# Two-layer attention and expert kernel: attention segments reordered batch-outermost, keys projected two segments ahead, values projected for two head pairs

### What does this kernel compute?

```python
x = x + attention(layernorm(x), ctx)      # layer 0
x = x + experts(layernorm(x))
x = x + attention(layernorm(x), ctx)      # layer 1
x = x + experts(layernorm(x))

def attention(x, context):                # x (4,512,256), context (4,1024,192)
    q = (x @ wq).reshape(B, Sq, 16, 64).transpose(0, 2, 1, 3)
    k = (context @ wk).reshape(B, Skv, 16, 64).transpose(0, 2, 1, 3)
    v = (context @ wv).reshape(B, Skv, 16, 64).transpose(0, 2, 1, 3)
    attn = softmax(einsum('bhid,bhjd->bhij', q, k) * 64 ** -0.5)
    out = einsum('bhij,bhjd->bhid', attn, v)
    return out.transpose(0, 2, 1, 3).reshape(B, Sq, 1024) @ wo + bo
```

### What was edited?

The batches become the outer order and the head pairs the inner one, and all 32 segments are written out. Only the split context of two batches is held (the norm phase prepares one, attention the others). Keys are projected two segments ahead, between `score` 1 and `score` 2; queries stand right behind the transposes; values are projected for two head pairs at once, 256 columns wide, half of them in each of two segments, between the `qk` parts. `pv` goes behind each `score` and no longer in front of it, 3, 0, 3 and 2 tiles of it, and the sums (`total`) are at the end of the same segment. The output product becomes three fp32r products of split operands. The low part of the weights moves from VectorE to GpSimd, the high part of the queries from ScalarE to VectorE, and the bias from GpSimd to VectorE.

```diff
-                        def segment(hp, b, first=False, ahead=True):      # TensorE
-                            if ahead:
-                                keys("K0", hp, b + 1)
-                            transpose_max(hp, b, first)
-                            if not first:
-                                total(hp, b - 1)
-                            qk(hp, b, 0)
-                            qk(hp, b, 1)
-                            if ahead:
-                                keys("K1", hp, b + 1)
-                            qk(hp, b, 2)
-                            if ahead:
-                                queries(hp, b + 1)
-                            qk(hp, b, 3)
-                            qk(hp, b, 4)
-                            if not first:
-                                output(hp, b - 1, 0)
-                            qk(hp, b, 5)
-                            if not first:
-                                output(hp, b - 1, 1, ahead)
-                            qk(hp, b, 6)
-                            qk(hp, b, 7)
+                        def segment(i):
+                            pair, n = i // 2 + 1, i % 2 * 2
+                            transpose_max(i)
+                            if i + 1 < SEGMENTS:
+                                queries(i + 1)
+                            for p in range(3):
+                                qk(i, p)
+                            if pair < PAIRS:
+                                project_values(pair, n)
+                            qk(i, 3)
+                            qk(i, 4)
+                            if pair < PAIRS:
+                                project_values(pair, n + 1)
+                            qk(i, 5)
+                            qk(i, 6)
+                            if i > 0:
+                                output(i - 1, 0)
+                            qk(i, 7)
+                            if i > 0:
+                                output(i - 1, 1)
+                            FILL = ((0, 1, 2), (), (3, 4, 5), (6, 7))
                             for qt in range(QT):
-                                pv(hp, b, 2 * qt, first)
-                                pv(hp, b, 2 * qt + 1, first)
-                                if ahead:
-                                    score(hp, b + 1, qt)
-                                    project_values(VALUES[qt], hp, b + 1, not first)
+                                if i + 1 < SEGMENTS:
+                                    score(i + 1, qt)
+                                for kv in FILL[qt]:
+                                    pv(i, kv)
+                                if qt == 1 and i + 2 < SEGMENTS:
+                                    for half in range(2):
+                                        keys(i + 2, half)
+                            total(i)
...
-                                nc.tensor.matmul(both, ctx_hi[:, keys_of], w_split[:, :, WV[0]], start=True, stop=False)
-                                nc.tensor.matmul(both, ctx_hl[:, keys_of], w_split[:, :, WV[1]], start=False, stop=False)
-                                last = nc.tensor.matmul(both[:, 0, :], ctx_lo[:, keys_of], w_hi[:, WV[0]], start=False, stop=True)
+                            for t in range(2):
...
+                                last = split_product(dst[:, t * 2 * P:(t + 1) * 2 * P],
+                                                     [(hi, wv[:, 0, WV[0]]), (hi, wv[:, 1, WV[0]]), (lo, wv[:, 0, WV[0]]),
+                                                      (hl, wv[:, 0, WV[1]]), (hl, wv[:, 1, WV[1]])])
...
-                                last = nc.tensor.matmul(bank(PLACE[f"OUT{half}"])[:, n * DIM:(n + 1) * DIM],
-                                                        o_sb[:, t * P:(t + 1) * P], wo_sb[:, :], start=True, stop=True)
+                                last = split_product(bank(PLACE[f"OUT{half}"])[:, t * DIM:(t + 1) * DIM],
+                                                     [(o_hi[:, rows], w_hi), (o_hi[:, rows], w_lo), (o_lo[:, rows], w_hi)])
...
                         def score(i, qt):                                 # TensorE
                             if qt > 0:
                                 pe.wait_ge(sem["max"], QT * i + qt)
                             else:
...
+                                if i > 0:
+                                    pe.wait_ge(sem["exp"], 8 * i)
...
+                        def segment(i):                                   # VectorE
+                            if i + 1 < SEGMENTS:
+                                low_keys(i + 1, 1)
+                            if i > 0:
+                                normalise(i - 1)
+                                low_output(i - 1)
+                            if i + 1 < SEGMENTS:
+                                high_queries(i + 1)
+                                low_queries(i + 1)
+                            if i > 0:
+                                add_output(i - 1)
+                            if i + 1 < SEGMENTS:
+                                for qt in range(QT):
+                                    maximum(i + 1, qt)
+                                    if qt == 2 and i + 2 < SEGMENTS:
+                                        low_keys(i + 2, 0)
...
+                        def segment(i):                                   # ScalarE
+                            pair, n = i // 2 + 1, i % 2 * 2
+                            max_rows(i)
+                            for p in range(3):
+                                exps(i, p)
+                            if i > 0:
+                                high_output(i - 1)
+                            exps(i, 3)
+                            if pair < PAIRS:
+                                values(pair, n)
+                            exps(i, 4)
+                            exps(i, 5)
+                            if pair < PAIRS:
+                                values(pair, n + 1)
+                            exps(i, 6)
+                            exps(i, 7)
+                            if i + 2 < SEGMENTS:
+                                for half in range(2):
+                                    high_keys(i + 2, half)
...
-            NCH = 2 * BATCH                                               # norm phase: pieces of context split
+            NCH = 2
```

More of the change, by code:

```diff
@@ L22 @@
 KVT = SKV // P
-WCOL = (KD + 4) * P
+WCOL = (KD + 2) * P + DIM
+VCOL = 4 * P
 MCOL = 2 * KD * P + DIM
@@ L183, in _ @@
                                 .then_inc(sem["hi"], 1)
-                            if source is not None and early + g < NCH:
-                                context(early + g)
+                            if source is not None and g < NCH:
+                                context(g)
                     @block.tensor
@@ L309, in half_of, with prepares @@
+                    def half_of(n):
                         return slice(n * BANK, (n + 1) * BANK)
[L311 to L317, removed]
+                    def prepares(i):
+                        return i // HP * 2 + i % HP if i % HP < 2 and (i // HP < BATCH - 1 or again) else None
@@ new lines, in _ @@
+                        load_weights(0)
+                        load_values(0)
+                        sp.dma_start(bias_sb, bias.partition_broadcast(P)).then_inc(sem["bias"], 16)
+                        load_weights(1)
+                        load_values(1)
+                        copy_keys(0)
+                        copy_queries(0)
+                        load_weights(2)
+                        copy_keys(1)
+                        load_weights(3)
+                        for i in range(SEGMENTS):
+                            segment(i)
@@ L357, in _ @@
                         pool.wait_ge(sem["one"], 4)
+                        low_weights(0)
                         nc.gpsimd.memset(row_max[:, :, :], 0.0).then_inc(sem["one"], 1)
[L359 to L373, removed]
@@ L375, in _ @@
-                        run(pool, segment)
+                        low_weights(1)
+                        low_values(0)
+                        low_weights(2)
+                        for i in range(SEGMENTS):
+                            segment(i)
                     @block.scalar
                     def _(act):
-                        def split_weights(hp, cols, done):
-                            act.wait_ge(sem["raw"], hp * 16 + 16)
-                            nc.scalar.activation(w_hi[:, cols], raw[:, cols], ACT.Copy).then_inc(sem[done], 1)
@@ L434, in _, with high_output @@
-                        split_weights(0, KQ, "whi")
-                        split_weights(0, VV, "whiv")
-                        for piece in LOWS:
-                            high(piece, 0, 0)
-                        for piece in VALUES:
-                            values(piece, 0, 0)
-                        run(act, segment)
+                        def high_output(i):
+                            act.wait_ge(sem["norm"], i + 1)
```

(138 more changed lines are left out.)

433 lines of the change are left out of this document (204 added, 229 removed).

### What does the profiler show before the change?

One profiled execution on the slowest core, in us unless ns is written; L12 is line 12 of the kernel. 1 busy time (PEld: TensorE's weight loads), 2 busy tenths in 40 slices (PEclk: granted clock), 3 DMA queues, 4 the chain that ended last, 5 costly groups with the idle time before them and its releaser, 6 DMA issues. The chain is left out here.

```text
span 2851.0 us, 40294 instructions
## 1 busy us (share of the span) xinstructions
PE 2647.2 (93%) x13254; PEld 1814.1 (64%) x13254; DVE 1999.4 (70%) x2552; ACT 1290.9 (45%) x1891; POOL 1336.2 (47%) x1054
## 2 busy tenths in 40 slices
PE   3999999999999879999999689999999999996895
PEld 2556565656565468888888555656565656554785
DVE  5677677777676567777777657677777767764795
ACT  3545454545454333333333344545454545443394
POOL 4665656565656501111111145656666565652245
PEclk9999999999999989999999789999999999997997
DMA  3111111111111020000000010111111101103312
GB/s 109 39 30 33 30 29 33 37 26 35 35 24 33 16 67 22 24 26 22 22 28 17 10 39 23 41 29 33 29 36 27 40 22 38 27 23 116 121 50 86
DMA packets 48850, 108.85 MB, mean 38 GB/s; under 512 B 7200, under 2 KB 22432, under 8 KB 47776
## 3 DMA queue, kind: packets, MB, share of 16 engines
q1 hardware_dynamic: 43952, 101.01, 12.5%
q0 software_dynamic: 1536, 4.20, 0.5%
q10 hardware_dynamic: 3312, 3.02, 0.3%
HBM read 47.64 MB, written 10.22 MB: 20 GB/s over the span
## 5 line engine op out<-in xcount | busy, mean ns | idle before, releaser
L372 POOL TENSOR_TENSOR L1a_psums<-L1a_psums,L1a_probs 128x512 f32<-128x512 f32 x384 | 481.3, 1302 | 50.0 <-ACT L1a_probs L407 50.0
L372 POOL TENSOR_TENSOR L0a_psums<-L0a_psums,L0a_probs 128x512 f32<-128x512 f32 x384 | 481.1, 1297 | 49.7 <-ACT L0a_probs L407 49.7
L471 DVE TENSOR_REDUCE L1a_row_max<-psum 128x2 f32<-128x2048 f32 x128 | 293.5, 2293 | 150.9 <-PE psum L584 150.8
L471 DVE TENSOR_REDUCE L0a_row_max<-psum 128x2 f32<-128x2048 f32 x128 | 293.5, 2293 | 150.7 <-PE psum L584 150.7
L802 POOL TENSOR_TENSOR L0e_w_lo<-L0e_raw,L0e_w_hi 128x768 fp32r<-128x768 f32 x34 | 63.7, 1873 | 497.7 <-ACT L0e_w_hi L816 497.7
L407 ACT ACTIVATE L1a_probs<-psum 128x1024 f32<-128x1024 f32 x256 | 253.4, 1025 | 76.7 <-PE psum L611 75.2
L407 ACT ACTIVATE L0a_probs<-psum 128x1024 f32<-128x1024 f32 x256 | 253.3, 1025 | 73.8 <-PE psum L611 72.2
L624 PE MATMUL psum<-L0a_probs,L0a_v 128*64 128x512 f32 x1024 | 247.3, 605 | 0.0
L624 PE MATMUL psum<-L1a_probs,L1a_v 128*64 128x512 f32 x1024 | 247.3, 604 | 0.0
L856 DVE SCALAR_TENSOR_TENSOR xres<-psum,L0e_weights_of,xres 128x256 f32<-128x256 f32 x544 | 225.6, 477 | 22.7 <-PE psum L1029 21.8
L372 POOL TENSOR_TENSOR L1a_psums<-L1a_probs 128x512 f32<-128x512 f32 x64 | 81.4, 1294 | 322.1 <-ACT L1a_probs L407 322.1
(11 more groups left out here) (348 smaller groups left out, 6224.4 us busy)
## 6 DMA issues: line engine op xcount, KB each, us to landing
L0a_k_hs<-L0a_k_st SPq DMA_DIRECT2D x64, 256.0 KB, 3.5
L1a_k_hs<-L1a_k_st SPq DMA_DIRECT2D x64, 256.0 KB, 3.4
L0e_raw<-in_experts SPq DMA_DIRECT2D x34, 384.0 KB, 3.0
L1weights<-in_sorted SPq DMA_DIRECT2D x2, 6144.0 KB, 17.9
L0a_q_hh<-L0a_q_hh SPq DMA_DIRECT2D x64, 128.0 KB, 2.3
L1a_q_hh<-L1a_q_hh SPq DMA_DIRECT2D x64, 128.0 KB, 2.3
L0a_raw<-in_attention SPq DMA_DIRECT2D x8, 384.0 KB, 3.2
L1a_raw<-in_attention SPq DMA_DIRECT2D x8, 384.0 KB, 3.1
```

The costliest lines, as they stand in the source:

```text
L372: nc.gpsimd.tensor_tensor(psums[:, h, :], a, probs[:, h, kv, :], ALU.add).then_inc(sem["acc"], 1)
L471: nc.vector.reduce_max(row_max[:, qt, 0:2 * 32].rearrange("p (h n) -> p h n", h=2)[:, :, 0], psum[:, 0:4 * BANK].rearrange("p (h k) -> p h ...
```

### How long did it take before?

| what | value |
|---|---|
| median of three runs | 2856.89 us (2852.82 to 2859.61) |
| the profiled execution's own time, and its span | 2852.76 us, 2851.0 us |
| busy over the span: PE, DVE, POOL, ACT | 93%, 70%, 47%, 45% |
| attention of layer 0, 85 to 981 us: busy PE, DVE, POOL, ACT | 881.95, 623.57, 552.14, 439.54 us of 896 |
| attention of layer 1, 1730 to 2640 us: busy PE | 871.61 us of 910 |
| granted clock in these two stretches | 1.00 and 0.98 |
| ACT exponential (L407), one of 8 in a segment | 1025 ns |
| DVE subtraction for the low part of keys or queries (L459, L455), one of 6 in a segment | 688 ns |
| DVE reciprocal (L476), one in a segment | 3357 ns |
| POOL addition of probabilities (L372), one of 14 in a segment | about 1300 ns |
| first product of keys, first transpose of maxima, first `pv` of layer 0 | at 43.1, 71.2 and 85.0 us |

### What did the forecast say?

The prediction took TensorE to bound both attention stretches. 68 us from 62 segments and some 6 us from layer 0's start gave 2857 - 74 = 2783 us, put at 2786 for small waits, range 2748 to 2828.

### What happened to the run time?

Run time went down by 2.4%.

| | before | after |
|---|---|---|
| median | 2854.86 us (2852.27 to 2859.61) | 2785.51 us (2784.89 to 2785.81) |
| ratio | | 0.9755, 95% interval 0.9738 to 0.9772 |
| span of the profiled execution | 2851.0 us | 2784.0 us |
| transposes to transposes, inside a layer | 28.74 us | 27.70 and 27.75 us in turn |
| PE, DVE, POOL, ACT busy | 93%, 70%, 47%, 45% | 92%, 75%, 54%, 46% |

The kernel is 69 us faster. These lines of the page after answer to the groups of before; the columns are line, engine, operation, shapes, count, busy time, mean of one, and idle time in front with what ended it.

A forecast was written before the change was run, and what follows sets the result against it.

The forecast's parts named there:

- TensorE as the bound, and a segment of 27.6 us: Both attention stretches: TensorE idles about 2%; a segment falls 1.1 us from 28.7, 68 us over 62 segments.
- The start: Layer 0's start gains some 6 us: six pieces of context fewer in the norm phase, less the bias on VectorE.
- The values 1.0 us cheaper by fewer, wider products: Value projection: 20 products of 256 columns replace 24 narrower ones, about 2.4 us a segment instead of 3.4.
- The output product at the same cost: Output product on TensorE: three fp32r products replace a float32 one at about the same cost.
- A wait of 0.6 us in front of the next segment's transposes: Fourth score quarter: the keys' two subtractions (1.4 us) delay the last maximum; transposes wait about 0.6 us, 3.9 in all.
- The wait for ScalarE's last exponential: The first score, now right behind the last `qk`, waits about 0.7 us for ScalarE's last exponential.
- The strongest way to slower: ScalarE's 11.3 us of work and the 3.36 us reciprocal hold `qk` up by 2 us: segment 29.6 us, kernel 2915.
- 13.4 us of `qk` half: The part of a segment with the `qk` parts, ahead of the first score's wait: 13.4 of the 27.6 us.
- 13.5 of scores: The score part of a segment, four turns of score with `pv` or keys: 13.5 of the 27.6 us.
- the four quarters: Score turns: score plus three `pv` 3.25, plus keys 3.15, plus three `pv` 3.3, the fourth 3.9 us.
- small waits: Whole kernel: the forecast was put at 2786 us instead of the summed 2783, to allow for small waits.

### Why was the prediction right in its sum, and where its steps missed?

The main cause of the 69 us is less TensorE time in each of 64 segments (a segment is one pair of heads for one batch): the work of TensorE's blocks fell from 28.16 to 26.71 us, its waits grew from 0.57 to 1.03 us, and so a segment went from 28.74 to 27.73 us. Between the first and the last segment of both layers this is 61.5 us; an earlier start of the first attention gives 6.2. With the old form of the value products and of the output product put back in the new kernel it took 2821.0 us, against 2785.5 with the new forms and 2852.4 before. So about 36 us are the cheaper form of the products. About 31 us are the new order together with the new division of work, the written-out form and the shorter start, which no run separates in full.

**TensorE as the bound, and a segment of 27.6 us: right.** The forecast took 1.1 us off a segment, 68 us in all; measured are 1.0 us and 61.5. The start was put at 6 us, for fewer pieces of context in the norm phase, and is 6.2; no run tests that reason. The forecast said that TensorE idled about 2% in both attentions before; it was 2% in layer 0 and 4% in layer 1 (871.61 us busy of 910).

**The values 1.0 us cheaper by fewer, wider products: the size nearly right, the cause half wrong.** The new values take 2.37 us a segment (forecast 2.4), against 3.28 before; the old quarter of 0.84 us was not four times the same, the last took 0.75. With the old products put back in the new place, writing both pairs over each other, the segment grew by 0.38 us only (2812.0 us). Five products of 256 columns do the work of six, two of them 128 wide, and the step behind a narrow one was 0.17 us instead of 0.12. The rest of the old price, 3.28 - 2.37 - 0.38 = 0.53 us, belonged to the place by this account: between scores (64 rows) and `pv` (64 columns). No run puts the new products into the old place, so this part is a difference and not a measurement.

**What the forecast left out: the changes of the array's shape.** Before, a quarter of a segment went through three blocks of different shapes: `pv` (probabilities times values), score, values. Now it goes through two, score and `pv` or score and keys. Each block costs more than its columns at its edges. This was measured with one half of the output product, 0.71 us of work that had filled a wait in front of the first score: put between that score and `pv` it cost 0.88 us in a segment (2837.8 us), put between two `pv` 1.06 us (2850.9 us). Each change added 0.17 to 0.18 us. The first of them lies between two fp32r blocks, so shape alone is enough for it. The second also goes between float32 and fp32r, a change that costs about as much without any change of shape (0.18 us, told below); for it the two are not separated. The Trainium skill, TensorEngine Tiling (Array Packing), section Key Properties, says that changing the tiling mode drains the TensorE. The traces agree that work stops for a moment at each change, 0.17 to 0.18 us here; that it is a drain they do not show by themselves. `pv` itself fell from 7.47 to 7.21 us a segment, as it stands in three blocks and no longer in four, and the last of them stands in front of the sums, whose stationary tile has the same shape: there two `pv` took 1.76 us, in front of a score 1.87. The keys went the other way, 2.38 to 2.53 us; both halves of them now stand between two scores.

**The output product at the same cost: a little wrong.** The time of its own products is the same, 0.71 against 0.68 us a half. But behind a float32 product the step from the next fp32r product to the one after it was 0.42 us instead of 0.24, though both products use the full array. With the float32 product put back, and the low part of its weights left out, the kernel took 2791.9 us, so the split form is worth 6 us, 0.10 us in a segment. My own estimate after seeing the trace, 19 us, was worse than the forecast's zero: the second late step lies in front of a wait and costs nothing there.

**A wait of 0.6 us in front of the next segment's transposes: it did not come.** The keys' two subtractions were to delay the last maximum, so that the last quarter took 3.9 us; it took 3.48. The timeline of DVE after the change, from the third maximum on (start, duration, instruction, idle before):

```profile
615.79 2.29 DVE L520 TENSOR_REDUCE L0a_row_max<-psum 128x2 f32<-128x2048 f32 x1 [0.90 <-PE psum L657]
618.12 1.39 DVE L514 TENSOR_TENSOR L0a_k_st<-psum,L0a_k_st 64x512 fp32r<-64x512 f32 x2
619.54 2.29 DVE L520 TENSOR_REDUCE L0a_row_max<-psum 128x2 f32<-128x2048 f32 x1
```

The maximum before it ended at 618.08, while TensorE was still in its `pv` and began score 3 only at 618.40. The keys' subtractions were under way by then, and so less of them stuck out. The last maximum ended at 621.83 and TensorE's own work at 621.88: the two chains tie. The forecast gave score 3 a start 0.1 us behind the maximum, where `pv` with its edges made it 0.3.

**The wait for ScalarE's last exponential, in front of the next segment's first scores, forecast 0.7 us: 0.69.** Not forecast was a second one, 0.34 us in front of the third `qk` part: with three parts in a row behind the queries, that part needs the first exponential (1.03 us), and only one part stands between to cover it. Before, half of the keys stood there. These two waits, 1.03 us a segment, are what the new order gives back; the old one had instead 0.57 us in front of its transposes.

**The strongest way to slower did not occur.** It was that ScalarE's work, or VectorE's reciprocal in front of the normalised output, holds the `qk` half up by 2 us. In the segment shown ScalarE had idle gaps of 0.2 to 0.6 us between exponentials from the third on, and the normalised output was ready at 599.62, 5.5 us behind the transposes and before anything asked for it.

**The loop.** With its hardware loop written out and nothing else changed, the old kernel took 2848.0 against 2852.4 us, ratio 0.9980 (0.9971 to 0.9990). That is 4.4 us, 3 to 8 by the interval, and none of it was in the forecast. Whether it adds to the new order's gain was not run.

Right sum, then, partly by luck, since errors cancel. The forecast added 13.4 us of `qk` half, 0.7 of wait and 13.5 of scores; measured are 13.26 + 0.34, 0.69 and 13.45. Inside the scores the four quarters were put at 3.25, 3.15, 3.3 and 3.9 us (13.6, entered as 13.5) and took 3.39, 3.19, 3.39 and 3.48: the last 0.42 too much, the other three 0.27 too little together. The edges of blocks were booked as the products' form. The terms gave 2783 us, and the step from there to 2786 us, 3 us for small waits, had no working; measured is 2785.5.

### What carries over to other kernels?

Where TensorE is the bound, count the changes between blocks (rows and columns of the stationary tile, float32 against fp32r) as well as columns: here 0.17 to 0.18 us each, so by estimate 11 us of the kernel for one change in each of 64 segments (13 us between the two runs that differ by one). Price a block from its start to the next block's start in the place where it will stand, not by the sum of its durations. And put filler work in front of the wait that it can hide in: the same 0.71 us of output product cost the kernel 52 us more when it stood one block later, behind the wait.

### What did the runs show of the hardware?

- A change of the stationary tile's shape (64 rows, 64 columns, full) cost 0.17 to 0.18 us each in the two runs that added one and two of them to a segment. The first was between fp32r blocks; the second was also one between float32 and fp32r.
- Behind a float32 product on the full array the step from one fp32r product to the next was 0.42 instead of 0.24 us.
- A 128-column fp32r product frees TensorE after 0.06 us, but the step behind it is 0.17 instead of 0.12 us. The loads of the stationary tiles came 0.11 to 0.12 us apart throughout. I read this as the next load setting the time; no run changes the load alone.
- VectorE's subtraction for the low part of the output, 128 x 512, reads two SBUF tiles. In 62 of its 64 instances a GpSimd addition was under way when it began; it took 1.53 to 1.54 us and ended 0.55 us after that addition. In the last segment of each layer GpSimd did nothing beside it, and it took 0.69 us. The kernel before shows the same in its subtraction for the weights: in the segment read above it took 0.96 us and ended 0.55 us after the addition under way. So GpSimd's addition accounts for the difference between 0.69, 0.96 and 1.54 us: the later it ends, the later the subtraction does. It was off the critical path in the segment shown.
